# Row statistics moved into the loops before them, 39 shorter expert steps, and probabilities split by GpSimd before the turn

## What was changed

The number of steps of the first routed feed-forward falls from 40 to 39, and its sixth hidden chunk, half of which was padding, becomes one product of 64 gate and 64 up columns. The statistics of rows (and the addition of h to x in the first feed-forward) are taken inside the attention and feed-forward loops, right after the store of a batch's rows; five stages that held them alone, and the one that added h, are gone. In the clipped attention GpSimd makes the f16 parts of the f32 probabilities, TensorE turns both parts in f16, and VectorE (even units) or ScalarE (odd units) copies them together out of PSUM, one step later than before. In the feed-forwards the gather and the turn of a step's rows stand one or more positions earlier.

```diff
-PICK_STEPS = TOKENS * PICKED // STEP_ROWS + EXPERTS
+PICK_STEPS = TOKENS * PICKED // STEP_ROWS + EXPERTS - 1
...
+        self.split_first = clip_mask is not None
+        self.later = 1 if self.split_first else 0
...
         e = [sb(f"exp{i}", [P, 512], F32) for i in range(2)]
-        pt = [[sb(f"pT_{p}{i}", [P, 512], F16) for p in ("hi", "lo")] for i in range(2)]
+        pt_both = [sb(f"pT{i}", [P, 2, 512], F16) for i in range(2)]
+        pt = [[x[:, k, :] for k in range(2)] for x in pt_both]
+        if a.split_first:
+            e_hi, e_lo = ([sb(f"exp_{p}{i}", [P, 4, KEYS], F16) for i in range(2)] for p in ("hi", "lo"))
...
+            def split_probs(b, s):
+                if not 0 <= s < nu:
+                    return
+                x, x_hi, x_lo = (y[s % 2][:].rearrange("p h k -> p (h k)") if y is not e else y[s % 2][:, 0:4 * KEYS]
+                                 for y in (e, e_hi, e_lo))
+                pool.wait_ge(exp_done, b.count(nu, s + 1))
+                wait(pool, t_full, b.count(nu, s - 1))
+                nc.gpsimd.tensor_tensor(x_hi, x, c.consts[:, 3:4].broadcast_to([P, 4 * KEYS]), ALU.mult).then_inc(e_cast, 1)
+                pool.wait_ge(e_cast, b.count(nu, s + 1))
+                nc.gpsimd.tensor_tensor(x_lo, x, x_hi, ALU.subtract).then_inc(e_split, 1)
+
+            if a.split_first:
+                over_steps(pool, nu, (split_probs,))
             if a.causal:
...
+            if a.norm_next is not None:
+                pool.wait_ge(var_done, TILES)
+            if a.norm_next == "layer":
+                rstd_of_rows(nc, c, pool, pow_done, a.second)
+            elif a.norm_next == "rms":
+                rms_of_rows(nc, c, pool, pow_done)
...
+                u = s - 1 - a.later
                 if not 0 <= u < nu:
+                    return
+                if a.split_first:
+                    pe.wait_ge(e_split, b.count(nu, u + 1))
+                    wait(pe, p_out[u % 2], b.count(nu // 2, u // 2))
+                    as_f16 = c.bank[2 + u % 2][:].bitcast(F16)
+                    for k, parts in enumerate((e_hi, e_lo)):
+                        for blk in range(4):
+                            at = k * 512 + blk * P
+                            last = nc.tensor.transpose(as_f16[0:kw, at:at + P], parts[u % 2][:, blk, :], c.ident_h[:])
+                    last.then_inc(t_full, 1)
                     return
                 wait(pe, exp_done, b.count(nu, u + 1))
...
                 t, h0, nh, kts = units[u]
-                wait(pe, p_lo, b.count(nu, u + 1))
+                if a.split_first:
+                    pe.wait_ge(p_out[u % 2], b.count(nu // 2, u // 2 + 1))
+                else:
+                    wait(pe, p_lo, b.count(nu, u + 1))
...
-                u = s - 1
-                if not 0 <= u < nu:
+                u = s - 1 - a.later
+                if not 0 <= u < nu or (a.split_first and u % 2 == 0):
+                    return
+                if a.split_first:
+                    act.wait_ge(t_full, b.count(nu, u + 1))
+                    wait(act, pv_full, b.count(nu, u - 1))
+                    nc.scalar.copy(flat(pt_both[1][0:kw]), c.bank[3][:].bitcast(F16)[0:kw]).then_inc(p_out[1], 1)
                     return
                 wait(act, t_full, b.count(nu, u + 1))
...
-                wait(act, t_full, b.count(nu, s - 1))
+                wait(act, e_split if a.split_first else t_full, b.count(nu, s - 1))
...
+                u = s - 1 - a.later
+                if not 0 <= u < nu or (a.split_first and u % 2 == 1):
+                    return
+                if a.split_first:
+                    dve.wait_ge(t_full, b.count(nu, u + 1))
+                    wait(dve, pv_full, b.count(nu, u - 1))
+                    nc.vector.tensor_copy(flat(pt_both[0][0:kw].bitcast(F32)), c.bank[2][0:kw]).then_inc(p_out[0], 1)
                     return
                 dve.wait_ge(p_hi, b.count(nu, u + 1))
...
+            def next_norm(b, s):
+                if a.norm_next is None:
+                    return
+                for what, _, at, steps in a.jobs:
+                    if what[:4] != "proj" or at + steps != s:
+                        continue
+                    first, n = (b.count(2, 0), 2) if what == "proj" else (b.count(2, int(what[4])), 1)
+                    dve.wait_ge(done[what], b.count(1, 1))
+                    if a.norm_next == "rms":
+                        x_rows, h_rows = (x[:, bass.ds(first, n), :] for x in (c.x, c.h))
+                        nc.vector.scalar_tensor_tensor(out=x_rows, in0=h_rows, scalar=c.gates[:, a.add_gate:a.add_gate + 1],
+                                                       in1=x_rows, op0=ALU.mult, op1=ALU.add).then_inc(added, 1)
+                    of = c.h if a.norm_next == "rms" else c.x
+                    for t in range(n):
+                        tile = b.count(2, t) if n == 2 else first
+                        nc.vector.bn_stats(c.stats[:, tile, :], of[:, tile, :]).then_inc(stat_done, 1)
+
             def early(b, s):
...
+                over_steps(dve, nu, (maxima, early, late, divide, normed_rows, probs_lo, next_norm, clip_bounds))
+            if a.norm_next is not None:
+                dve.wait_ge(stat_done, TILES)
+                for t in range(TILES):
+                    nc.vector.bn_aggr(c.mv[:, t, :], c.stats[:, t, :]).then_inc(var_done, 1)
 
...
+        hid = (nh - 1 if f.half else nh) * P
+        row = 2 * hid + (P if f.half else 0)
+        up_off, gate_off, both_off, down_off = 0, hid, 2 * hid, DC * row
+
+        def lanes(j):
+
+            return slice(P // 2, P) if f.half and j == nh - 1 else slice(0, P)
+
+        def gate_at(j):
+
+            return (slice(0, P // 2), slice(0, SEQ)) if f.half and j == nh - 1 else (slice(0, P), slice(SEQ, 2 * SEQ))
         if routed:
 
...
-                if s != -7:
+                if s != max(-10, -2 * nh):
...
-                steps = (0, 1, n_steps - 2, n_steps - 1)
+                steps = (0, 1, n_steps - 3, n_steps - 2)
...
+                for i, off in enumerate((both_off - s * P,) if f.half and s == nh - 1 else (gate_off, up_off)):
                     for d in range(DC):
                         last = three_products(nc, c.bank[ring(b, s)][:, i * SEQ:(i + 1) * SEQ],
-                                              weight(b, d * 2 * hid + off + s * P, P),
+                                              weight(b, d * row + off + s * P, P),
                                               [x[:, d, :] for x in xt[b.off % 2]], d == 0, d == DC - 1)
...
+                                          [x[lanes(j), j, t * P:(t + 1) * P] for x in g[b.off % 2]],
+                                          [x[lanes(j)] for x in weight(b, down_off + j * DIM, DIM)], j == 0, j == nh - 1)
...
-                if s != -3:
+                if s != -4:
...
                 act.wait_ge(up_full, b.count(nh, s + 1))
-                nc.scalar.activation(silu[ring(b, s)][:], c.bank[ring(b, s)][:, 0:SEQ], ACT.Silu,
...
-        e0 = ExpertWeights(nc, ctx, "l0e", dram["w_l0e"], 6)
+        e0 = ExpertWeights(nc, ctx, "l0e", dram["w_l0e"], 6, half=True)
...
-                attention(nc, c, Attention("a0", "cross16", w["l0x"], gate=0, add_mask=dram["mask_t"], biased=True), w["l0s"], e0)
+                attention(nc, c, Attention("a0", "cross16", w["l0x"], gate=0, add_mask=dram["mask_t"], biased=True,
+                                            norm_next="layer", second=2), w["l0s"], e0)
             if stage == 1:
-                norm_stats(nc, c, "n1", second=2)
-                a1 = Attention("a1", "self16", w["l0s"], affine=True, store="h+")
+                a1 = Attention("a1", "self16", w["l0s"], affine=True, store="h+", norm_next="rms", add_gate=4)
                 a1.norm_g, a1.norm_b = dram["l0_g1"], dram["zeros"]
                 attention(nc, c, a1, None)
                 with ExitStack() as stage_ctx:
                     r = make_routing(nc, c, stage_ctx, "m1")
-                    norm_rows_of_h(nc, c, "m1n")
-                    add_h(nc, c, "m1a", 4)
                     gain = dict(norm_g=dram["l0_g2"], norm_b=dram["zeros"])
...
             if stage == 2:
                 norm_stats(nc, c, "n2", have_stats=first <= 2)
-                attention(nc, c, Attention("a2", "cross64", w["l1x"], gate=1, biased=True), None, e2)
+                attention(nc, c, Attention("a2", "cross64", w["l1x"], gate=1, biased=True, norm_next="layer"), None, e2)
             if stage == 3:
-                norm_stats(nc, c, "n3")
                 quantized_linear(nc, c, "q3", 5, w["l2x"])
             if stage == 4:
```

More of the change, by code:

```diff
@@ L111, in over_steps @@
         body(At(i, 1, n))
-    for b in (n - 2, n - 1, n):
+    for b in range(n // 2 * 2 - 2, n + 1):
         body(At(None, b, n))
@@ L286, with __init__ @@
 class ExpertWeights:
-    def __init__(self, nc, ctx, tag, w_dram, hidden):
```

(38 more changed lines are left out.)

96 lines of the change are left out of this document (55 added, 41 removed).

## The computation

```python
x = x + tanh(g_xattn[0]) * L0_xattn(layernorm(x), ctx, ctx, mask, ...)   # additive mask
x = x + tanh(g_ffn[0])   * L0_ffn(layernorm(x), ...)
...
x = x + tanh(g_xattn[2]) * L2_xattn(layernorm(x), ctx, ctx, mask, ...)   # clipped
...
def _L0_ffn(x):
    h = x + attention(rmsnorm(x, g1))            # causal, 16 heads of 16
    return h + moe(rmsnorm(h, g2))
def moe(x):                                      # 8 experts, 2 of them for each token
    g = silu(x @ wg[e]); u = x @ wu[e]           # hidden width 704 = 5.5 * 128
    return sum over the two experts of combine * ((g * u) @ wd[e])
def _L2_xattn(q, k, v, mask):                    # 16 heads of 16, 77 keys
    scores = clip(q @ k.T / 4, -100, 100)
    scores = where(mask == 0, -inf, scores)
    return softmax(scores) @ v @ wo.T + bo
```

## The kernel as it stood

| quantity | value |
|---|---|
| median of 3 runs | 4082.85 us (4076.45 to 4086.74) |
| the profiled execution's own time | 4082.77 us |
| its span in the profile | 4081.0 us |
| TensorE (PE) busy | 3119.8 us, 76% of the span |
| VectorE (DVE) busy | 2677.4 us, 66% |
| ScalarE (ACT) busy | 1882.9 us, 46% |
| GpSimd (POOL) busy | 1146.1 us, 28% |
| mean granted TensorE clock | 0.876 of full speed |

### Profiler output for the unedited kernel

One profiled execution on the slowest core, in us unless ns is written; L12 is line 12 of the kernel. 1 busy time (PEld: TensorE's weight loads), 2 busy tenths in 40 slices (PEclk: granted clock), 3 DMA queues, 4 the chain that ended last, 5 costly groups with the idle time before them and its releaser, 6 DMA issues. The chain is left out here.

```text
span 4081.0 us, 97777 instructions
## 1 busy us (share of the span) xinstructions
PE 3119.8 (76%) x35196; PEld 2533.6 (62%) x35196; DVE 2677.4 (66%) x6240; ACT 1882.9 (46%) x5146; POOL 1146.1 (28%) x1081
## 2 busy tenths in 40 slices
PE   4887699992399999399994289952286399998993
PEld 3665577771278888388883167741165377777882
DVE  4777578776755555477776878868743577674556
ACT  3776577771133433255662067741022256663330
POOL 6882433323144444583002000012043500000000
PEclk9998799995599999699997599975598699998998
DMA  3441000002177776341000000011065100000001
GB/s 109 145 145 47 2 1 0 0 1 96 73 211 228 228 227 191 104 136 57 0 0 15 0 7 4 3 58 51 33 180 143 56 5 0 0 1 4 0 0 44
DMA packets 149152, 265.74 MB, mean 65 GB/s; under 512 B 14414, under 2 KB 98190, under 8 KB 148990
## 3 DMA queue, kind: packets, MB, share of 16 engines
q1 hardware_dynamic: 123246, 221.12, 16.6%
q0 software_dynamic: 25744, 42.45, 5.0%
HBM read 195.89 MB, written 67.63 MB: 65 GB/s over the span
## 5 line engine op out<-in xcount | busy, mean ns | idle before, releaser
L897 ACT CAST a_pT_hi<-bank 77x512 f16<-77x512 f32 (+1 forms) x704 | 412.6, 586 | 462.2 <-PE bank L736 458.9
L908 ACT ACTIVATE a_exp<-bank,a_shift 128x77 f32<-128x77 f32 (+1 forms) x2048 | 554.5, 353 | 34.5 <-DVE a_shift L1019 31.1
L1049 DVE TENSOR_TENSOR a_pT_lo<-bank,a_pT_hi 77x512 f16<-77x512 f32 (+1 forms) x704 | 478.5, 680 | 38.6 <-ACT a_pT_hi L897 32.7
L1019 DVE TENSOR_REDUCE a_shift<-bank 128x4 f32<-128x308 f32 (+2 forms) x576 | 314.1, 545 | 259.4 <-PE bank L413 119.9
L736 PE MATMUL bank<-ident,a_exp 128*77 128x128 f32 (+1 forms) x2816 | 467.6, 290 | 0.0
L391 POOL TENSOR_TENSOR norm_tmp<-mean_var,consts 128x32 f32<-128x32 f32 x8 | 1.9, 235 | 1208.0 <-DVEq L370 1208.0
L411 PE MATMUL bank<-a_v_hi,a_pT_hi 77*128 77x17 f16 (+2 forms) x2816 | 302.1, 180 | 39.0 <-DVE a_pT_lo L1049 38.5
L736 PEld LDWEIGHTS bank<-ident,a_exp 128*77 128x77 f32 (+1 forms) x2816 | 310.1, 148 | 32.4 <-issue 0.2
L413 PE MATMUL bank<-a_v_hi,a_pT_lo 77*128 77x17 f16 (+2 forms) x2816 | 298.2, 179 | 0.0
L412 PE MATMUL bank<-a_v_lo,a_pT_hi 77*128 77x17 f16 (+2 forms) x2816 | 297.9, 179 | 0.0
L1695 ACT ACTIVATE m_silu<-bank 128x256 f32<-128x256 f32 x304 | 116.8, 384 | 386.4 <-PE bank L413 381.2
(11 more groups left out here) (437 smaller groups left out, 10256.2 us busy)
## 6 DMA issues: line engine op xcount, KB each, us to landing
h_resident<-l0e_split SPq DMA_DIRECT2D x20, 1536.0 KB, 6.9
weights<-l0e_split SPq DMA_DIRECT2D x20, 1536.0 KB, 6.5
w_stage<-in_w_l0e SPq DMA_DIRECT2D x72, 256.0 KB, 2.9
l0e_split<-expert_split SPq DMA_DIRECT2D x72, 256.0 KB, 2.5
h_resident<-l2e_split SPq DMA_DIRECT2D x16, 1024.0 KB, 5.4
h_resident<-l0e_split SPq DMA_DIRECT2D x20, 768.0 KB, 4.7
weights<-l0e_split SPq DMA_DIRECT2D x20, 768.0 KB, 4.7
w_stage<-in_w_l2e SPq DMA_DIRECT2D x48, 256.0 KB, 2.9
```

The costliest lines, as they stand in the source:

```text
L897: nc.scalar.copy(pt[u % 2][0][0:kw, :], c.bank[2 + u % 2][0:kw, :]).then_inc(p_hi, 1)
L908: last = nc.scalar.activation(e[s % 2][:, i * w:(i + 1) * w], src[:, i * w:(i + 1) * w], ACT.Exp, bias=shift[:, s % 2, i:i + 1], scale=1.0)
L1019: nc.vector.tensor_reduce(shift[:, u % 2, 0:nh], src, AX.X, ALU.max, negate=True).then_inc(top_done, 1)
L1049: nc.vector.tensor_tensor(pt[u % 2][1][0:kw, :], c.bank[2 + u % 2][0:kw, :], pt[u % 2][0][0:kw, :], ALU.subtract).then_inc(p_lo, 1)
```

## On the chip

Run time went up by 0.64%.

| | kernel before | with the change |
|---|---|---|
| median | 4086.41 us (4076.45 to 4087.53, 5 runs) | 4107.06 us (4103.65 to 4121.84, 5 runs) |
| ratio, 95% interval | | 1.0064 (1.0042 to 1.0086) |
| span of the profiled execution | 4081.0 us | 4105.3 us |
| mean granted TensorE clock | 0.876 | 0.876 |
| packets of instruction code | 102 | 149 |

The change makes the kernel 0.64% slower.

The account below looks back on a forecast made before the run. TensorE was taken to set the pace in the first routed feed-forward, VectorE between stages, and TensorE, working in order, in the clipped attention; 38 + 70 - 5 + 13 = 116 us less than 4082.85 gave 3967 us, 8 in 10 between 3935 and 3998.

Parts of the forecast that it names:

- The stages that were taken out: Between stages, where only VectorE works: five statistics passes and the addition of h, 62 us, plus about 8 us of boundaries, 70 us.
- a product's time for each product saved in the first routed feed-forward: First routed feed-forward, TensorE setting the pace: 12.5 us for a dropped step plus 26 us for saved products, 38 us in all.
- 13 us of waits won in the clipped attention: Clipped attention: little won by f16 turns, but waits like the 0.79 us on VectorE can be won, counted as 13 us.
- 5 us lost in the first attention: Additive-mask attention at the start, VectorE 32.21 of 40 us busy: moved work may give back 5 us.
- in loops where TensorE is the limit the moved work is hidden: Loops that take in the row statistics and the addition of h: where TensorE is the limit, the moved work is hidden.
- The term of the products: First routed feed-forward: halving the last hidden chunk saves 6 products in each of 39 steps, 0.66 us each, 26 us.
- The waits on VectorE that were to go: Clipped attention: waits like the 0.79 us on VectorE can be won, as eight subtractions per batch become four copies.
- The danger named as the strongest way to a slower time: Clipped attention: GpSimd and VectorE block each other, unit 4.2 us not 2.7, adding 190 us; slower by over 0.3%: chance 0.03.

## Review

### Why the prediction was wrong

Forecast were 3967 us, 116 less than before; measured were 4107.06, and by the ratio 0.64% more than before. The stages that were taken out gave nearly what was forecast (70 us forecast, 60 measured). What failed is the rest of the sum: it had nothing for the place of the code (34 us lost), a product's time for each product saved in the first routed feed-forward (38 us forecast, 0.6 won), 13 us of waits won in the clipped attention (21 lost), 5 us lost in the first attention (16 measured), and nothing for the second routed feed-forward (15 lost).

**The main cause of the measured slowdown was not in the sum at all: TensorE's code.** The cross attention of the second layer was taken to keep its time, as TensorE is the limit there and hides the moved statistics. It went from 504.7 to 539.0 us, +34, which is more than the whole slowdown of 24 between the two profiles. The change lengthens TensorE's program ahead of that loop of 1711 instructions, and at its new place the loop's code is loaded again from pass to pass (a pass is two batches): nine packets of 16 KB a pass, two waits of 2.8 and about 2 us for which the profile shows neither data nor a semaphore, and a granted clock of 0.89 instead of 1.00 behind them. Two runs show it in both directions. With 62 small products added to the changed kernel, which only move the code, it took 4076.16 us, a ratio of 0.9995 (0.9970 to 1.0019) to the kernel before. With the same 62 products added to the kernel before, that one took 4110.97 us, a ratio of 1.0085 (1.0063 to 1.0107), with the same two waits. The forecast's step "in loops where TensorE is the limit the moved work is hidden" was right for the moved work itself in this loop (30.15 us a batch as before, once the code lay well); it left out that the code has a place.

The Trainium skill has this in "Runtime: NRT & Kernel Launch", section "Instruction fetch mechanics": an engine's code comes in blocks of 16 KiB, 256 instructions, and a taken branch to a block that is not at hand waits for its load. The traces agree on the 16 KiB (2.44 MB in 149 packets) and on the wait. They do not agree with the same section's remark that only two such blocks are held: the loop of 1711 instructions ran whole passes without a packet where it lay well.

**Without that, the change would still have won next to nothing, because other loops lost 53 us of the 60 and the first feed-forward won none.**

The first routed feed-forward was forecast 38 us shorter, 12.5 for one step and 0.66 us of six products in each of 39 steps; from its first silu to its last scatter it took 549.7 us, 550.3 before. The step did go, and the start was 8 us quicker. The term of the products had the wrong sign: six products fewer made a step longer, 13.1 us against 12.5 with the sixth chunk made whole again and nothing else put back, and with that the feed-forward took 528.2 us. The forecast took a product for a time. The 0.66 us were saved, but a product of 64 rows next to one of 128 starts 0.20 us after its neighbour instead of 0.11, four times a step, which is 0.4 us, and the wait for VectorE between two steps grew (0.82 us from start to start, where it is 0.24 with the whole chunk), which is 0.6 more. Together they undo the saving and add 0.3 us of the 0.62 by which the half chunk lengthens a step; the parts were read from the timeline, not run one by one, and what makes up the rest stays open. The diff's line that prepares the next stage's weights one step earlier made TensorE wait 14.9 us ahead of the last step, but the same work came behind the last silu before, and the last two steps with their scatters grew only from 60.1 to 63.9 us.

The clipped attention was forecast 13 us shorter and took 21 more. The waits on VectorE that were to go did not: TensorE's wait for the copy of q went from 0.61 to 1.34 us a batch, because the statistics of the next stage, 0.74 us, stand ahead of it. With the statistics taken out it took 371.8 us instead of 382.6. With the statistics left in, and the probabilities again turned in f32 and split by ScalarE and VectorE, it took 377.7: the new split cost some 5 us (the f16 turns were no quicker, 0.48 us against 0.50). Both together, if they add, leave some 5 us over the 361.6 of before, for which no run was made. The danger named as the strongest way to a slower time, GpSimd and VectorE holding each other up, did not come: GpSimd took 0.70 and 0.77 us a unit and kept up.

The attention with the additive mask was forecast to lose 5 us and lost 16, of which part may be chance: five kernels that share the changed stage took 353.6 to 369.0 us in it, two with the old one 344.3 and 345.5. With the statistics out it took 351.2 us, and the stage put back cost 10 us: there the move was worth nothing, as far as one execution tells.

The second routed feed-forward was not in the sum and took 15 us more. With turn and gather put back at their old places it took 197.4 us, 197.0 before; TensorE's waits for gathered rows were up to 7.2 us long with the new places and up to 4.9 with the old.

Summed up: 60 us won between the stages; 34 lost to code, 21 in the clipped attention, 16 in the first attention, 15 in the second routed feed-forward, 1 in the causal attention, and nothing won in the first routed feed-forward. Between the forecast, 116 us less, and the profiles, 24 more, lie 140 us: 37 of them in the first routed feed-forward, 34 each in the code and in the clipped attention, 15 in the second routed feed-forward, 11 in the first attention and 10 between the stages. The code is what made the kernel slower than before; most of what kept it from being faster lies in the loops.

### What to carry to other kernels

Work that goes from a stage of its own into a loop is won only where the loop has a limit elsewhere: in the cross attention the statistics were free; in the clipped attention, where TensorE waits for a copy that VectorE makes in order, they cost what their stage had cost. Cut two profiles at work that the next stage waits for: a wait that only moved across a cut looks like a loss on one side and a gain on the other. When a long loop gets slower though its own work did not change, look at the packets of instruction code in its stretch and at waits put down to "issue", and move the code by some idle instructions before anything else is blamed. Fewer products are not less time where they bring a second shape into a stream of equal ones, or uncover a wait for another engine: read the distance from start to start at both.

### What the runs showed of the hardware

TensorE ran a loop of 1711 instructions through passes without loading any code in three kernels, and in five others loaded nine packets of 16 KB in nearly every pass; a pass of two batches then took 66 to 69 us instead of 60.3. Moving the loop by 124 instructions was enough to turn one into the other, both ways.

A stop of TensorE cost more than its length: a pass with two waits of 5 us together lost 7.7 us, and the granted clock was 0.89 in the 30 us that begin with them, where it had been 1.00 in the 30 us before.

The change between products of 64 and of 128 rows spread their starts to 0.20 us, where products of one shape started 0.11 us apart, at a granted clock of 1.00.
